# Softmax denominators as a power of minus one on GpSimd, in a fused attention and mixture-of-experts kernel

**Trace summary.** One profiled execution on the slowest core, in us unless ns is written; L12 is line 12 of the kernel. 1 busy time (PEld: TensorE's weight loads), 2 busy tenths in 40 slices (PEclk: granted clock), 3 DMA queues, 4 the chain that ended last, 5 costly groups with the idle time before them and its releaser, 6 DMA issues.

```text
span 587.5 us, 13121 instructions
## 1 busy us (share of the span) xinstructions
PE 481.0 (82%) x3248; PEld 239.0 (41%) x3249; DVE 467.1 (80%) x1271; ACT 279.6 (48%) x656; POOL 240.6 (41%) x334
## 2 busy tenths in 40 slices
PE   0558878877787778888416999999999999999985
PEld 0112222222232322332212466666666665666664
DVE  4767888999999998984354688787787777878778
ACT  2216875777777776767200333333333333333343
POOL 6622233666666665444542033333233323333330
PEclk9999997999999997999855799999999999999999
DMA  3298565666666665565653223222232222322597
GB/s 105 58 282 230 167 185 160 188 184 191 193 189 191 193 192 171 171 201 148 201 171 97 76 88 91 79 83 85 73 97 82 76 84 87 89 85 89 162 340 231
DMA packets 84465, 86.12 MB, mean 147 GB/s; under 512 B 11177, under 2 KB 74688, under 8 KB 84416
## 3 DMA queue, kind: packets, MB, share of 16 engines
q1 hardware_dynamic: 76464, 67.95, 40.3%
q0 software_dynamic: 6864, 17.32, 8.3%
q10 hardware_dynamic: 1088, 0.26, 0.2%
HBM read 46.68 MB, written 27.93 MB: 127 GB/s over the span
## 4 chain that ended last, share of the span: by engine, by line
PE 54%; DVE 22%; DMA 9%; issue 4%; SPq 3%; ACT 3%; POOL 3%; ACTq 1%; DVEq 0%; POOLq 0%
PE bank L1040 24%; PE bank L1060 12%; DVE mx L742 11%; PE bank L917 5%; PE bank L927 5%; DMA att_raw<-area 4%; PE bank L1051 3%; DVE work L792 3%; PE bank L1070 3%; DVE xs L889 3%; DMA work<-att_raw 2%; SPq L308 2%; ACT work L570 1%; DMA area<-in_ctx 1%; SPq L352 1%
## 5 line engine op out<-in xcount | busy, mean ns | idle before, releaser
L742 DVE TENSOR_REDUCE mx<-bank 128x2 f32<-128x512 f32 x256 | 170.3, 677 | 15.0 <-PE bank L934 13.5
L570 ACT ACTIVATE work<-bank 128x512 f32<-128x512 f32 x256 | 150.6, 602 | 64.8 <-PE bank L927 60.4
L1040 PE MATMUL bank<-wgu,work 128*128 x316 | 153.2, 608 | 2.0 <-ACT work L637 2.0
L545 POOL DMA_INDIRECT yd<-work,idxc x79 | 77.9, 986 | 179.1 <-DVE work L869 174.8
L927 PE MATMUL bank<-area 64*128 64x256 bf16 x512 | 101.2, 281 | 34.6 <-DVE mx L742 24.9
L934 PE MATMUL bank<-area 62*128 62x256 bf16 x512 | 108.3, 298 | 25.5 <-DMA area<-work 15.7
L917 PE MATMUL bank<-work 128*32 128x256 f32 x1024 | 84.8, 405 | 0.3
L1060 PE MATMUL bank<-wdn,work 128*128 x316 | 81.6, 381 | 1.6 <-ACT work L649 1.6
L637 ACT COPY work<-bank 128x256 f32<-128x256 f32 x79 | 29.4, 372 | 108.1 <-PE bank L1051 106.9
L858 DVE TENSOR_TENSOR work<-bank,area 128x512 f32<-128x512 f32 x79 | 54.6, 692 | 31.8 <-PE bank L1040 29.9
L927 PEld LDWEIGHTS bank<-area 64*128 64x128 bf16 x512 | 30.6, 95 | 120.5 <-ACT work L570 80.0
(11 more groups left out here) (146 smaller groups left out, 543.3 us busy)
## 6 DMA issues: line engine op xcount, KB each, us to landing
area<-work SPq DMA_DIRECT2D x192, 64.0 KB, 2.3
work<-xd SPq DMA_DIRECT2D x79, 136.0 KB, 2.1
wgu<-in_L_ffn_gate_up_proj SPq DMA_DIRECT2D x16, 512.0 KB, 4.3
wgu<-yd SPq DMA_DIRECT2D x15, 512.0 KB, 9.4
wdn<-in_L_ffn_down_proj SPq DMA_DIRECT2D x16, 256.0 KB, 5.3
att_raw<-area SPq DMA_DIRECT2D x16, 256.0 KB, 4.9
work<-att_raw SPq DMA_DIRECT2D x64, 64.0 KB
area<-_L_ffn_gate_up_proj_bias SPq DMA_DIRECT2D x8, 512.0 KB, 6.8
```

The costliest lines, as they stand in the source:

```text
L545: nc.gpsimd.indirect_dma_start(out=yd, out_offset=IndexOnAxis(idxc[:, x:x + 1], 0), in_=ysb[:, x], in_offset=None, bounds_check=TOPK * TOK ...
L570: nc.scalar.activation(prob[:, n % HEADS], ST[n % 2][:], ACT.Exp, scale=SCALE).then_inc(S["exp_ready"], 1)
L742: nc.vector.tensor_reduce(mx[:, t % 2, to:to + 2], S1[at % 2][:].rearrange("p (c l) -> p c l", c=2), AX.X, ALU.max).then_inc(S["max_ready" ...
L1040: ins = nc.tensor.matmul(GU[slot % 2][:], xT[:, slot % 2, c * P:(c + 1) * P], wgu[:, e, c], start=(c == 0), stop=(c == HC - 1))
```

**Old kernel.**

| what | value |
|---|---|
| time, median of 3 | 588.45 us (587.95 to 594.34) |
| profiled execution: its time, its span | 589.28 us, 587.5 us |
| busy, share of the span: PE, DVE, ACT, POOL | 82%, 80%, 48%, 41% |
| chain that ended last: PE, DVE, DMA, POOL | 54%, 22%, 9%, 3% |
| chain, by line: `mx` L742, reciprocal L792 | 11%, 3% |

**Computes.**

```python
# x, ctx: (32, 64, 256); 8 heads; E = 16 experts, top 4 of them
def xattn(q, k, v, gamma):                       # per head, on 8 channels
    qk = jnp.einsum('bhdq,bhdl->bhql', qh, kh) * scale
    sm = jax.nn.softmax(qk, axis=-1)
    return gamma * jnp.einsum('bhql,bhdl->bhdq', sm, vh).reshape(B, Dv, Lq)

def ffn(x):
    logits = x @ router_weight.T + router_bias
    top_val, top_idx = jax.lax.top_k(logits, 4)
    top_val = softmax(top_val)
    # each expert: gate_up, clipped gate * sigmoid(1.702 * gate), (up + 1) * glu, down
    # out = sum over the four experts of top_val * expert(x)

x = x + tanh(g_xattn) * xattn(layernorm(x), ctx, ctx, gamma)
x = x + tanh(g_ffn) * ffn(layernorm(x))
```

**Patch.** POOL gets a constant column of -1 and raises the whole `den` tile to that power just ahead of its multiply, waiting for its end before it goes on. DVE's two reciprocals a tile, and the semaphore that told POOL of them, are gone. DVE writes the eight top values straight into `top`, without `best` and the copy. The matmuls of the ranks move from position 4 to 6, DVE's three instructions behind them from 5, 6, 7 to 7, 8, 9, and the logits from 12 to 13.

```diff
+        minus_one = sb("minus_one", [P, 1], F32)
...
+            nc.gpsimd.memset(minus_one[:], -1.0).then_inc(S["half_set"], 1)
+            pool.wait_ge(S["half_set"], 2)
...
                     pool.wait_ge(nd_in[r], 64 * (uh + 1))
-                    pool.wait_ge(S["recip"], 2 * (u + 1))
-                    link = chain(pool, S["x1_link"], 1, u)
+                    link = chain(pool, S["x1_link"], 2, u)
+                    link(nc.gpsimd.tensor_tensor(den[:, r], den[:, r], minus_one[:].to_broadcast([P, L]), ALU.pow))
                     link(nc.gpsimd.tensor_tensor(nat[:, r], nat[:, r], den[:, r], ALU.mult))
...
-                        nc.vector.max(best[:], lg[:]).then_inc(S["route_link"], 1)
+                        nc.vector.max(top[:, u], lg[:]).then_inc(S["route_link"], 1)
...
-                        nc.vector.tensor_copy(top[:, bass.ds(u, 1)], best[:].unsqueeze(1))
-                        nc.vector.max_index(tidx[:], best[:], lg[:]).then_inc(S["route_link"], 1)
+                        nc.vector.max_index(tidx[:], top[:, u], lg[:]).then_inc(S["route_link"], 1)
...
-                    if at == 5:
+                    if at == 7:
                         dve.wait_ge(S["ranks"], u + 1)
...
-                    if at == 6:
+                    if at == 8:
...
-                    if at == 7:
+                    if at == 9:
...
-                    if s.on(3) and at in (10, 11):
-                        u, uh, r = s.tile(3)
-                        dve.wait_ge(nd_in[r], 64 * (uh + 1))
-                        mine = den[:, r, P * (at - 10):P * (at - 9)]
-                        nc.vector.reciprocal(mine, mine).then_inc(S["recip"], 1)
...
-                    if at == 4 and s.on(5):
+                    if at == 6 and s.on(5):
                         u, uh, r = s.tile(5)
                         pe.wait_ge(S["route1"], u + 1)
...
-                    if at == 12 and s.on(4):
+                    if at == 13 and s.on(4):
                         u = s.tile(4)[0]
                         pe.wait_ge(S["h_T_copied"], u + 1)
```

More of the change, by code:

```diff
@@ L144, in flamingo_gated_kernel @@
         top = sb("top", [P, NT, 8], F32)
-        best = sb("best", [P, 8], F32)
         tidx = sb("tidx", [P, 8], U32)
@@ L184, in flamingo_gated_kernel @@
             scores scores_T max_ready exp_ready pv_ready mpart_ready mpart_link m_T m_T_copied
-            v_T v_T_copied o_copied recip x1_ready x1_link stats2 stats2_link rstd2 h_ready h_T
+            v_T v_T_copied o_copied x1_ready x1_link stats2 stats2_link rstd2 h_ready h_T
             h_T_copied logits route_link route1 ranks route2 scattered counts table_link tile_rows_ready tile_rows_T table_ready stacks_set minus_set half_set zpay_set late_link late_consts
@@ L441, in _ @@
             nc.gpsimd.memset(minus_half[:], -0.5).then_inc(S["half_set"], 1)
-            pool.wait_ge(S["half_set"], 1)
+            nc.gpsimd.memset(minus_one[:], -1.0).then_inc(S["half_set"], 1)
+            pool.wait_ge(S["half_set"], 2)
             nc.gpsimd.memset(stk[:, 0, 0].bitcast(F32), 0.0).then_inc(S["stacks_set"], 1)
```

**Outcome.** New time over old: 2.086, so slower.

| | before | after |
|---|---|---|
| time, median | 590.98 us (587.95 to 594.34, 4 runs) | 1226.67 us (1225.86 to 1227.51, 4 runs) |
| span of the profiled execution | 587.5 us | 1225.7 us |
| busy, share of the span: PE, DVE, ACT, POOL | 82%, 80%, 48%, 41% | 42%, 36%, 23%, 73% |
| POOL busy | 240.6 us | 897.6 us |

The kernel before has one execution more here than in the table ahead of the prediction, hence the other median. The ratio after to before is 2.086, with a 95% interval of 2.078 to 2.095: the kernel takes twice the time. Times in this document are medians of all executions and ratios are taken over the fast ones alone (some executions of a kernel are a per cent or two slower), so the ratio is not the 2.076 of the two medians.

The account below looks back on a forecast made before the run. DVE was taken to bound the attention stage, and POOL after the change. A 9.2 us power less 5.3 us idle adds 3.9 us a step, 58 us over 15 intervals, less a few: 588.45 + 55 = 643 us, range 560 to 740.

Parts of the forecast that it names:

- a power of more than 5.3 us makes POOL the bound: Attention stage: POOL busy 10.0 of a 15.34 us step, idle 5.3 us; a longer power makes POOL the bound.
- DVE bounds the attention stage: Attention stage before the change: DVE busy 16.88 of 17.00 us, PE 14.25, POOL 11.11.
- all of the work taken from it lies on the path: Two reciprocals of 0.939 us and one copy of 0.474 us leave DVE each step, 2.35 us together, all on the path.
- The sign, slower: Whole kernel: chance 0.55 for slower by over 1%, 0.07 for within 1%, 0.38 for faster by over 1%.
- the price of the power: POOL's 128x256 power: no measured row of that shape; between 1.05 us and 81 us, estimated at 9.2 us.
- geometric middle: Estimate of 9.2 us for POOL's power, between 0.316 us extra paid once and paid for every column.
- the forecast's own sum: Each step at least 9.2 - 5.3 = 3.9 us longer, 58 us over 15 intervals, less a few: 588.45 + 55 = 643 us.
- 5.3 us of POOL's idle time: POOL's idle time in each 15.34 us step, taken off the power's 9.2 us, leaving 3.9 us.
- The strongest rival: Power mostly start-up cost, one to two us, fits POOL's idle time: 558 us; chance of faster by over 1%: 0.38.
- the rival's step: Attention step shrinks from 15.34 us towards PE's 12.9 us, about 2 us in each of 15 steps.
- the moved ranks and logits: Attention stage: moving them was said to take only short waits away; no size given.

**Why the prediction missed.**

**The main cause.** One instruction, GpSimd's power of 128x256 values, takes 41.17 us, and it runs 16 times in the path: 658.7 us. The time rose by 635.7 us (medians). With the power taken out and DVE's reciprocals put back, all else of the change kept, the kernel took 588.79 us, ratio 1.004 (0.999 to 1.008) to the kernel before. With the power on half of the columns, and DVE's reciprocal on the others, it took 898.25 us. With a product of the same operands in the power's place, 0.62 us long, it took 591.19 us.

**Where the bound lies: right after the change, only half right before it.** The forecast said that a power of more than 5.3 us makes POOL the bound. It does: POOL is busy 41.2 of 41.3 us while the other three engines stand. The forecast also said that DVE bounds the attention stage before and that all of the work taken from it lies on the path. DVE was indeed busy for all 15.03 us of a full-clock step, though at 90% or more in only nine of the stage's twenty slices; but taking that work away gained nothing, as the last paragraph of this section shows. The sign, slower, was right, but it came out of an estimate without evidence, and with a chance of 0.55: that part is luck.

**The step that failed: the price of the power.** The forecast took a geometric middle between paying 0.316 us once (1.05 us in all) and for every column (81 us): 9.2 us. Measured 41.17 us, 4.5 times as much and within a factor of two of the upper bound. The price did lie between the two bounds, but nothing spoke for the middle of them. A second width settles it: 128 columns took 20.77 us, so a column costs 0.159 us and the start 0.37 us. About half of the excess seen on one column is paid for each column. It was this term that took the time out of its range: the forecast's own sum with the measured price, 588.45 + 15 x (41.17 - 5.3), gives 1126.5 us in place of 643.

The Trainium skill, "GPSIMD Engine Reference", section "Elementwise — side-by-side cycle accounting", gives about 2.6 cycles an element for a plain operation of two inputs, and 4497 ns for an addition of 2048 columns, which is 2.2 ns a column. The trace of the kernel before agrees: from 0.243 us for 32 columns to 0.738 us for 256 is 2.2 ns a column. The power's 159 ns a column is some 70 times that.

**A second step that failed: the idle time that was to absorb it.** The forecast took 5.3 us of POOL's idle time off the power in each step. Hardly any of that was there to be used. POOL's multiplies by the inverted denominators, before and then after (min/median/max ns, first and last start in us):
```profile
L534 POOL TENSOR_TENSOR work<-work x16: 717/736/750, 75.1 to 299.6; 128x256 f32<-128x256 f32 x16
```
```profile
L535 POOL TENSOR_TENSOR work<-work x16: 722/722/727, 114.3 to 939.9; 128x256 f32<-128x256 f32 x16
```
The 15 steps between them took (939.9 - 114.3) / 15 = 55.04 us, against (299.6 - 75.1) / 15 = 14.97 us before: 40.07 us more, of a power of 41.17 us, so only 1.1 us was absorbed. POOL's idle time is time in which it waits for DVE's variances and slots. In the trace DVE waits meanwhile for scores, and PE makes these only behind its transpose of the maxima, which POOL splits behind the power. The wait follows the power instead of hiding it.

This also fills in the sum. 15 x 40.07 = 601 us. The sum of the forecast counted 15 powers; the sixteenth, ahead of the first multiply, makes that 39 us later (114.3 against 75.1 us). Behind the last multiply the kernel is 2 us shorter. Together that is 638 us, the difference of the two spans.

**The way to the other side.** The strongest rival was a power of one to two us and a step shrunk to PE's 12.9 us, 558 us in all. Its condition was met by a product in the power's place (0.62 us), and the kernel took 591.19 us, ratio 1.007 (1.003 to 1.011). So the 2.35 us of DVE were not worth 2 us a step, and the rival's step fails as well: thirteen steps took 197.8 us, against 197.9 us before, though DVE's busy time in them fell from 188.7 to 170.9 us. The clock doesn't explain that: over all executions the mean granted clock was 0.937 in this kernel and 0.950 in the kernel before on that chip, and by the times of the kernel before at its various clocks (2.4 us for 0.01, an estimate) that is worth 3 us, where the rival promised 30. In that kernel POOL's scatters, product, multiply and addition came onto the chain of work that holds the step, where they had not been before, since the change makes the slots for the scatters later. The forecast had called the moved ranks and logits harmless. With the ranks back at their old positions beside the product the kernel took 585.02 us, ratio 0.996 (0.990 to 1.001), so the move costs 1% at most; with DVE's reciprocals in place it cost nothing that could be measured. With early ranks POOL was off the chain, which alternated between PE's products and DVE's maxima: one limit gave way to the next, and the time stayed. Having DVE's norms a position or two earlier as well made the kernel slower, 592.97 us, ratio 1.008 (1.005 to 1.012), with PE at half clock for 58 us of thirteen steps, against 13 us before. Issuing the loads of the next tile's score operands ahead of the loads of the sums changed nothing (585.03 us). Whether these orders lower the clock, or something else does, stays open: no run holds it fixed.

**What to carry to other kernels.**

A call of one column doesn't price a call of 256: where a function on an engine has been seen at one width only, measure it at two before it is moved, and read an average of two far bounds as "unknown", not as a forecast. Idle time of an in-order engine absorbs new work only if what it waits for doesn't itself wait for that work. An engine that is busy all of a step isn't yet the only bound: here taking 2.35 us a step from DVE put POOL on the chain, taking POOL off put PE and DVE's maxima there, and neither gained time.

**What the runs showed of the hardware.**

- GpSimd's power in float32 on 128 partitions took 0.549, 20.77 and 41.17 us for 1, 128 and 256 columns (the first with an exponent of -0.5, the others of -1), which is 0.37 us and 0.159 us a column. The spread is next to nothing: 41.136 to 41.180 us. A product on the same operands took 0.62 us, DVE's two reciprocals of the same values 1.88 us.
- The traces of kernels that took work from DVE show more of the attention stage with TensorE at its lower clock: of thirteen steps 20 us with the copy gone alone, 17 us with the product, 37 and 28 us with early ranks, 58 us with early norms, against 13 us before, one trace each. In the last of them four steps with a granted clock of 0.79 or 0.80 took 16.6 to 16.8 us, where the kernel before had 15.03 us at full clock. Among executions of the kernel before, 0.01 less of mean granted clock went with 2.4 to 3.1 us more, by chip. Which of the two brings the other wasn't separated.
